# A two-tile attention and feed-forward kernel on eight cores: every step of its four compute engines in another order

### Which function is being tuned?

```python
x = x + L0_attn(L0_cond(x, cond))           # 8 heads of 8, Wqk and Wv 64 wide, Wo
h = L0_cond2(x, cond)                       # grouped conv, 9 taps, plus bias per entry
x = x + L0_ffn(h)                           # layernorm(h@lat -> fc2  +  relu(h@up)**2 @ down); up 512x1024
...
x = x + L1_attn(L1_cond(x, cond))           # layernorm, quantize, q/k/v, rope, softmax, quantize, Wo
z = L1_cond2(x, cond)                       # 32x32 mix per entry
# 16 experts of 56, the best two by z @ gate_w.T; u and g are 896x512
x = x + ((silu(z @ g.T) * (z @ u.T)) * share_of_expert) @ d.T
```

### What was edited?

TensorE now takes the first feed-forward of both tiles in one go: `conv:1` ahead of `latgate:0`, all four `up` parts ahead of `down:0`, then `mix1:0`, and `down:1` between `mix1:0` and `turnx:0`, so ahead of the whole second attention but `mix1:0`. In the last feed-forward `u` stands ahead of `g` for most parts. In the first attention both tiles' steps alternate, and `latw` steps and other fillers have new places. The other engines' lists are in the order that goes with it, many banks are others, and the unused matmuls are 87 in other places instead of 80 (13 of them ahead of `attb`, 7 ahead of `mix1:0`, 11 ahead of `turnk:0`, 8 ahead of `vrep1:0`). Three waits are added, for steps that could rely on an earlier one's wait in the order before. The work of each step is the same.

```diff
--- before.py
+++ after.py
@@ -86,39 +86,41 @@
     "sync": """
         z:0 z:1""",
     "gpsimd": """
-        weight.0 weight.1 weight.2 weight.3 weight.4 weight.5 weight.6 phase:0 gates hp:0 weight.7 weight.8 weight.9
-        weight.10 weight.11 weight.12 weight.13 weight.14 weight.15 weight.16 weight.17 norm0:0 hp:1 norm1:0
-        weight.18 weight.19 weight.20 weight.21 weight.22 weight.23 weight.24 norm0:1 weight.25 norm1:1 weight.26
-        weight.27 weight.28 weight.29 weight.30 weight.31 weight.32 weight.33 weight.34 silu.0:0 weight.35 weight.36
-        weight.37 weight.38 silu.1:0 weight.39 weight.40 silu.0:1 weight.41 silu.1:1""",
+        weight.0 weight.1 weight.2 weight.3 weight.4 phase:0 weight.5 gates weight.6 weight.7 weight.8 weight.9
+        weight.10 weight.11 weight.12 hp:0 weight.13 weight.14 weight.15 weight.16 weight.17 weight.18 hp:1 norm0:0
+        norm1:0 weight.19 weight.20 weight.21 weight.22 norm0:1 weight.23 weight.24 weight.25 norm1:1 weight.26
+        weight.27 weight.28 weight.29 weight.30 weight.31 weight.32 weight.33 silu.0:0 weight.34 weight.35 weight.36
+        weight.37 weight.38 weight.39 silu.1:0 weight.40 silu.0:1 weight.41 silu.1:1""",
     "scalar": """
-        gelu.0 gelu.1 attexp ctx latw.0 rows.0 latw.1 y0:0 identb y0:1 q0:0 latw.2 q0:1 rows.1 soft0:0 latw.3 weight.0
-        weight.1 rows.2 weight.2 wide0:0 turnp0:0 sum0:0 soft0:1 weight.3 weight.4 gates phase:0 wide0:1 weight.5 weight.6
-        weight.7 weight.8 weight.9 hp:0 sum0:1 turnp0:1 hs:0 weight.10 weight.11 f:0 weight.12 weight.13 sq.0:0
-        phase:1 weight.14 weight.15 fs:0 weight.16 weight.17 sq.1:0 hp:1 gs.0:0 ternary.0 hs:1 gs.1:0 ternary.1
-        ternary.2 ternary.3 f:1 sq.0:1 sq.1:1 xqT:0 fs:1 weight.18 gs.0:1 weight.19 weight.20 gs.1:1 weight.21
-        weight.22 weight.23 weight.24 weight.25 qT1:0 weight.26 soft1.0:0 weight.27 v1:0 weight.28 pT1.0:0 xqT:1
-        weight.29 soft1.1:0 weight.30 pT1.1:0 wide1:0 weight.31 sum1:0 weight.32 weight.33 weight.34 v1:1 qT1:1 oqT:0
-        soft1.0:1 soft1.1:1 pT1.0:1 pT1.1:1 weight.35 wide1:1 zs:0 weight.36 sum1:1 weight.37 silu.0:0 oqT:1 choose:0
-        weight.38 weight.39 silu.1:0 zs:1 weight.40 choose:1 weight.41 silu.0:1 es.0:0 silu.1:1 es.1:0 es.0:1 es.1:1""",
+        gelu.0 gelu.1 attexp latw.0 rows.0 y0:0 y0:1 q0:0 q0:1 weight.0 soft0:0 weight.1 soft0:1 latw.1 wide0:0
+        turnp0:0 rows.1 weight.2 sum0:0 wide0:1 latw.2 weight.3 turnp0:1 rows.2 sum0:1 ctx weight.4 weight.5 latw.3
+        phase:0 hp:0 phase:1 gates hs:0 weight.6 weight.7 hp:1 weight.8 weight.9 hs:1 weight.10 weight.11 ternary.0
+        weight.12 sq.0:0 ternary.1 weight.13 weight.14 sq.1:0 f:0 weight.15 weight.16 gs.0:0 fs:0 weight.17 ternary.2
+        identb gs.1:0 ternary.3 weight.18 weight.19 f:1 weight.20 weight.21 sq.0:1 sq.1:1 fs:1 weight.22 gs.0:1
+        weight.23 gs.1:1 xqT:0 weight.24 weight.25 weight.26 qT1:0 soft1.0:0 v1:0 weight.27 xqT:1 soft1.1:0 pT1.0:0
+        wide1:0 pT1.1:0 sum1:0 weight.28 weight.29 weight.30 qT1:1 weight.31 weight.32 weight.33 v1:1 oqT:0 soft1.0:1
+        soft1.1:1 pT1.0:1 weight.34 pT1.1:1 wide1:1 zs:0 weight.35 sum1:1 choose:0 oqT:1 silu.0:0 zs:1 weight.36
+        weight.37 weight.38 choose:1 weight.39 silu.1:0 weight.40 es.0:0 silu.0:1 es.1:0 weight.41 es.0:1 silu.1:1
+        es.1:1""",
     "vector": """
-        soft share mixw.0 product.0 mixw.1 rowlow.0 product.1 product.2 latw.0 latw.1 k0:0 k0:1 soft0:0 v0:0 latw.2 latw.3 sum0:0 vb0:0
-        soft0:1 o0:0 x1:0 v0:1 sum0:1 rowlow.1 rowlow.2 mixw.2 vb0:1 mixw.3 magnitude.0
-        magnitude.1 magnitude.2 magnitude.3 o0:1 hs:0 magnitude.4 magnitude.5 gs0:0 magnitude.6 x1:1 magnitude.7 magnitude.8 magnitude.9 fs:0
-        scales gs.0:0 hs:1 gs.1:0 clamp.0 clamp.1 norm0:0 clamp.2 gs0:1 norm1:0 quant1:0 clamp.3 fs:1 gs.0:1 gs.1:1
-        rope:0 km1:0 norm0:1 soft1.0:0 norm1:1 quant1:1 soft1.1:0 vb1:0 sum1:0 rope:1 o1:0 km1:1 quant2:0 soft1.0:1
-        soft1.1:1 x3:0 vb1:1 sum1:1 zs:0 o1:1 quant2:1 silu.0:0 choose:0 x3:1 zs:1 silu.1:0 choose:1 silu.0:1 es.0:0
-        es.1:0 silu.1:1 es.0:1 es.1:1 z:0 z:1""",
+        soft share mixw.0 product.0 mixw.1 rowlow.0 product.1 mixw.2 latw.0 k0:0 k0:1 v0:0 soft0:0 product.2 soft0:1
+        sum0:0 vb0:0 v0:1 sum0:1 o0:0 vb0:1 latw.1 x1:0 o0:1 rowlow.1 latw.2 mixw.3 rowlow.2 x1:1 latw.3 magnitude.0
+        magnitude.1 magnitude.2 magnitude.3 magnitude.4 hs:0 magnitude.5 magnitude.6 magnitude.7 magnitude.8
+        magnitude.9 gs0:0 scales hs:1 clamp.0 gs.0:0 fs:0 gs0:1 clamp.1 clamp.2 gs.1:0 clamp.3 norm0:0 fs:1 gs.0:1
+        gs.1:1 norm1:0 quant1:0 norm0:1 rope:0 km1:0 norm1:1 soft1.0:0 quant1:1 soft1.1:0 vb1:0 sum1:0 rope:1 o1:0
+        km1:1 quant2:0 soft1.0:1 soft1.1:1 x3:0 sum1:1 vb1:1 zs:0 o1:1 quant2:1 choose:0 silu.0:0 x3:1 zs:1 choose:1
+        es.0:0 silu.1:0 silu.0:1 es.1:0 es.0:1 silu.1:1 z:0 es.1:1 z:1""",
     "tensor": """
-        hidden.0@0 hidden.1@1 logits@2 latw.0@3 attb@4 turned@5 latw.1@6 ctx@7
-        mix0:0@0 mix0:1@1 qk0:0@2 latw.2@3 vt0:0@6 qk0:1@0 latw.3@5 score0:0@7 vrep0:0@1 turnp0:0@2 score0:1@3 val0:0@6 sum0:0@5 out0:0@0 vt0:1@7 phase:0@1 turnp0:1@2
-        vrep0:1@3 conv:0@6 sum0:1@5 hturn:0@0 val0:1@7 out0:1@1 latgate:0@2 up.0:0@4 phase:1@3 turnf:0@0 up.1:0@5
-        conv:1@6 bitsum@7 turns.0:0@2 turns.1:0@3 hturn:1@1 down:0@4 latgate:1@0 mix1:0@1 up.0:1@2 up.1:1@3
-        turns.0:1@4 turnx:0@5 turnf:1@6 turns.1:1@7 kv1:0@0 q1:0@1 down:1@2 turnk:0@3 turnq:0@4 score1.0:0@5 mix1:1@6
-        vrep1:0@7 turnp1.0:0@0 score1.1:0@1 turnx:1@2 kv1:1@3 q1:1@4 turnp1.1:0@5 val1:0@6 sum1:0@7 turnk:1@0
-        turno:0@1 turnq:1@2 vrep1:1@3 score1.0:1@4 score1.1:1@5 turno2:0@6 out1:0@7 turnp1.0:1@0 turnp1.1:1@1
-        cmix:0@2 val1:1@3 sum1:1@4 gate1:0@5 turno:1@6 g.0:0@7 turno2:1@0 u.0:0@1 out1:1@2 g.1:0@3 cmix:1@4 u.1:0@5
-        gate1:1@6 turng.0:0@7 g.0:1@0 turng.1:0@1 u.0:1@2 u.1:1@3 turng.0:1@4 g.1:1@5 down1:0@6 turng.1:1@7 down1:1@0""",
+        hidden.0@0 hidden.1@1 logits@2 attb@3 turned@4 latw.0@5 latw.1@6 mix0:0@7 mix0:1@0 qk0:0@1 qk0:1@2 vt0:0@7
+        score0:0@0 ctx@5 score0:1@1 latw.2@2 vrep0:0@7 turnp0:0@0 vt0:1@4 sum0:0@1 turnp0:1@7 val0:0@0 vrep0:1@4
+        out0:0@1 sum0:1@0 val0:1@4 latw.3@7 phase:0@6 out0:1@0 conv:0@5 phase:1@1 hturn:0@4 conv:1@2 latgate:0@6
+        hturn:1@3 bitsum@0 up.0:0@7 up.1:0@5 latgate:1@1 up.0:1@4 turns.0:0@2 turnf:0@0 turns.1:0@3 up.1:1@7 down:0@5
+        turns.0:1@6 turnf:1@2 turns.1:1@0 mix1:0@3 down:1@1 turnx:0@4 kv1:0@7 q1:0@5 turnk:0@2 mix1:1@6 turnq:0@0
+        score1.0:0@3 score1.1:0@4 vrep1:0@1 turnx:1@5 turnp1.0:0@2 q1:1@0 turnp1.1:0@3 kv1:1@7 sum1:0@6 val1:0@5
+        turnk:1@4 turno:0@1 turnq:1@2 score1.0:1@3 score1.1:1@6 turno2:0@0 vrep1:1@5 out1:0@4 turnp1.0:1@2
+        turnp1.1:1@7 cmix:0@1 val1:1@0 sum1:1@3 u.0:0@6 turno:1@4 gate1:0@2 g.0:0@7 turno2:1@5 u.1:0@1 out1:1@3
+        turng.0:0@0 cmix:1@4 g.1:0@2 gate1:1@5 g.0:1@7 u.0:1@6 u.1:1@3 turng.1:0@4 g.1:1@5 turng.0:1@0 down1:0@2
+        turng.1:1@1 down1:1@7""",
 }
 
 MIXED = ((0, (0,)), (0, (1,)), (1, (0, 1)), (2, (0, 1)))
@@ -127,9 +129,8 @@
 
 
 SPIN_TEXT = """
-    hidden.0 7 hidden.1 4 logits 3 latw.0 6 vrep0:0 4 val0:0 4 out0:0 3 vt0:1 1 hturn:0 4 out0:1 2 hturn:1 1 mix1:0 5
-    turns.1:1 2 score1.0:0 3 mix1:1 5 vrep1:0 3 turnx:1 4 kv1:1 3 val1:0 2 turnk:1 2 turno:0 3 turno2:0 1 out1:0 3
-    turnp1.1:1 2 turno2:1 2 cmix:1 1"""
+    hidden.0 7 hidden.1 4 logits 4 attb 13 hturn:0 2 mix1:0 7 kv1:0 4 turnk:0 11 score1.0:0 4 vrep1:0 8 turnx:1 3
+    q1:1 2 sum1:0 5 turno:0 4 score1.0:1 4 turnp1.1:1 3 turng.0:0 2"""
 
 
 def steps(text):
@@ -962,6 +963,8 @@
                               start=False, stop=(q == Q - 1))
                 last.then_inc(S[name], 1)
             elif name == "vt0":
+                pe.wait_ge(S["p3_in"], 16)
+                after(pe, S, "y0", i)
                 for q in range(Q):
                     last = mm(bank(name, i)[:, 0:HE0], y[:, i, q * P:(q + 1) * P], qkv[:, q, P:P + HE0],
                               start=(q == 0), stop=(q == Q - 1))
@@ -1033,6 +1036,7 @@
                                   (latgate[0][:, q, :], latgate[1][:, q, :]), q == 0, q == Q - 1)
                 last.then_inc(S["latgate"], 1)
             elif name == "up":
+                after(pe, S, "hs_low", i)
                 if i == 0 and n == 0:
                     lows(pe, 4)
                 for q in range(Q):
@@ -1141,6 +1145,7 @@
                 last.then_inc(S["gate1"], 1)
             elif name in ("g", "u"):
                 first = GW if name == "g" else UW
+                after(pe, S, "zs_low", i)
                 if i == 0 and n == 0:
                     lows(pe, 13 if name == "g" else 17)
                 for q in range(Q):
```

### What did one profiled run look like?

The page is one execution under the profiler, slowest core; times in us unless marked ns, Lnnn a source line. Parts: engine busy times, 40 slices in busy tenths (PEclk is TensorE's granted clock), DMA queues, the critical chain, the costliest instruction groups (busy, mean ns, idle before and its releaser), DMA issues.

```text
span 157.5 us, 2287 instructions; the slowest of 8 cores (152.8 to 157.5 us)
## 1 busy us (share of the span) xinstructions
PE 146.7 (93%) x831; PEld 112.5 (71%) x835; DVE 92.8 (59%) x211; ACT 66.5 (42%) x139; POOL 61.8 (39%) x70
## 2 busy tenths in 40 slices
PE   6999799999989999999999886899989999999991
PEld 5877688558457768868688564667678779998780
DVE  1012922838988135789874989999938336821431
ACT  3150422574835889513772242862762151303010
POOL 7000000195799980041098435583000079440200
PEclk9999968999999999999999999999999999999999
DMA  5899999836406663000026233174000002000011
GB/s 123 217 300 304 316 343 324 288 98 188 139 12 239 165 219 121 0 2 0 0 80 175 99 117 117 19 225 156 4 2 0 0 0 71 0 0 0 4 67 67
DMA packets 6843, 18.10 MB, mean 115 GB/s; under 512 B 560, under 2 KB 1200, under 8 KB 6832
## 3 DMA queue, kind: packets, MB, share of 16 engines
q1 hardware_dynamic: 6832, 17.96, 36.9%
HBM read 17.43 MB, written 0.52 MB: 114 GB/s over the span
## 4 chain that ended last, share of the span: by engine, by line
PE 55%; DVE 19%; POOL 13%; issue 8%; ACT 3%; DVEq 0%; POOLq 0%; ACTq 0%
POOL w_low L381 10%; PE psum L176 9%; PE psum L178 9%; PE psum L177 9%; PE psum L892 8%; PE psum L950 2%; PE psum L961 2%; DVE inverse_sums L710 2%; DVE arena L797 1%; DVE psum L610 1%; ACT arena L414 1%; PE psum L898 1%; PE psum L940 1%; PE psum L1072 1%; DVE arena L611 1%
## 5 line engine op out<-in xcount | busy, mean ns | idle before, releaser
L381 POOL TENSOR_TENSOR w_low<-stage,w_high 128x512 fp32r<-128x512 f32 (+2 forms) x42 | 49.6, 1217 | 39.1 <-ACT w_high L414 39.0
L892 PE MATMUL psum<-ones 128*128 128x512 f32 x80 | 30.0, 493 | 1.4 <-POOL ones L358 1.4
L414 ACT ACTIVATE w_high<-stage 128x512 fp32r<-128x512 f32 (+2 forms) x42 | 23.3, 593 | 5.9 <-DMA stage<-in_g 2.5
L176 PE MATMUL psum<-w_high,h_split 128*128 128x448 f32 (+2 forms) x56 | 21.7, 388 | 0.0
L178 PE MATMUL psum<-w_high,h_split 128*128 128x448 f32 (+2 forms) x56 | 20.3, 363 | 0.0
L892 PEld LDWEIGHTS psum<-ones 128*128 128x128 f32 x80 | 16.3, 224 | 5.5 <-issue 1.9
L177 PE MATMUL psum<-w_low,h_split 128*128 128x448 f32 (+2 forms) x56 | 20.3, 362 | 0.0
L414 ACT ACTIVATE arena<-psum 128x512 f32<-128x512 f32 (+3 forms) x22 | 11.2, 516 | 20.0 <-PE psum L884 6.1
L408 POOL TENSOR_TENSOR arena<-arena,choice 128x448 f32<-128x448 f32 x4 | 3.7, 937 | 29.1 <-DVE choice L843 19.2
L176 PEld LDWEIGHTS psum<-w_high,h_split 128*128 128x128 f32 x56 | 10.6, 189 | 1.9 <-issue 0.8
L176 PE MATMUL psum<-w_high,inner_split 128*128 128x512 f32 x30 | 11.9, 395 | 0.0
(11 more groups left out here) (202 smaller groups left out, 266.5 us busy)
## 6 DMA issues: line engine op xcount, KB each, us to landing
bit_stage<-in_bits SPq DMA_DIRECT2D x1, 2560.0 KB, 22.9
stage<-in_up SPq DMA_DIRECT2D x4, 512.0 KB, 14.0
stage<-in_down SPq DMA_DIRECT2D x4, 512.0 KB, 3.4
stage<-in_g SPq DMA_DIRECT2D x4, 448.0 KB, 3.4
stage<-in_u SPq DMA_DIRECT2D x4, 448.0 KB, 3.3
stage<-in_d SPq DMA_DIRECT2D x3, 512.0 KB, 3.6
tables<-in_pack SPq DMA_DIRECT2D x1, 706.0 KB, 12.1
tables<-in_pack SPq DMA_DIRECT2D x1, 566.0 KB, 23.5
```

The lines of the kernel that those rows point to most:

```text
L176: pe.matmul(out, lhs[0], rhs[0], start=start, stop=False)
L381: g.tensor_tensor(low, src, f32(high), ALU.subtract).then_inc(w_low, 1)
L414: copy = lambda dst, src, **k: a.activation(dst, src, ACT.Copy, **k)
L892: mm(bank(name, i, n), ones[:, 0:P], ones[:, :], start=True, stop=True)
```

### What were the times without the change?

| | us |
|---|---|
| median of 3 runs | 160.79 (159.26 to 161.86) |
| the profiled execution | 159.18 |
| its span on the slowest core (cores: 152.8 to 157.5) | 157.5 |
| TensorE busy in it, unused matmuls included | 146.7 (93%) |
| VectorE / ScalarE / GpSimd busy | 92.8 / 66.5 / 61.8 |

### What was expected?

TensorE bounds until down:1 ends, VectorE through the second attention, then TensorE again. Terms -4 + 3.2 - 1.2 + 0.5 = -1.5 us, with perhaps 1 us more from the u/g hand-over, gave 158.3 us; range 154.3 to 162.3.

### What happened to the run time?

New time over old: 0.973, so faster.

The kernel takes 154.87 us (median; 154.57 to 154.98) against 160.96 us for the one before on the same chips (159.26 to 161.86): ratio 0.973, 95% interval 0.968 to 0.978, so 2.7% faster. The span of the slowest core fell from 157.5 to 153.3 us.

A forecast was written before the change was run, and what follows sets the result against it.

The forecast's parts named there:

- Which engine bounds which stage: Whole span: TensorE from first feed-forward to the end of down:1, VectorE through second attention, TensorE from 116 us to the end.
- `down:1` ends about 4 us earlier: First feed-forward: phase:1 and conv:1 replace unused matmuls, three steps move behind down:1, which ends near 82 us, not 86.
- `down:0` waits at most 1 us for the casts: First feed-forward: GpSimd's casting released down:0 at 58.4 us; now later, down:0 should wait little, up to 1 us.
- `rope:0` costs 3.2 us, the earlier `norm0:1` gives 1.2 back: VectorE's second attention: rope:0 falls behind down:1, plus 3.2 us; norm0:1 no longer waits behind km1:0, about minus 1.2 us.
- 1 us from the hand-over to `u` and `g`: Last feed-forward: u first leaves the tanh and choice of experts more room; fewer stalls may give 1 us more.
- 0.5 us for the unused matmuls ahead of `attb`: Early in the kernel: the 13 unused matmuls ahead of attb may cost 0.5 us.
- The way to slower, `hs:0` 3 us later: First attention: tiles in step delay hs:0, late weight.6/weight.7 casts hold up.0:0: 164 us; slower by over 2% had 0.17.

### Why was the prediction right, and where its terms were off?

Forecast were 158.3 us (154.3 to 162.3), against 160.79 before, with chances of 0.41 for faster by over 2%, 0.42 for within 2% and 0.17 for slower. Measured were 154.87 us, 2.7% faster; the forecast itself was 1.6% faster and leaned to neither of the first two. The direction and the main trade held (an earlier `down:1` against a later `rope:0`). The gain was larger than the sum, 6.1 us between the medians and 4.2 us between the spans of the profiled executions instead of 2.5, and the time lies only 0.6 us above the lower end of the range; one term of the sum was too small, and one was wrong. Step by step:

- **Which engine bounds which stage: right.** Behind the change TensorE fills the first feed-forward (busy 36.3 of 36.8 us) and the last one (37.9 of 38.0), and VectorE the second attention (30.0 of 32.0 us).
- **`down:1` ends about 4 us earlier: right in sign, too small.** It ended at 80.07 us on the slowest core instead of 86.11, so 6.0 us earlier, and 5.6 us earlier on two cores with a like start. The mis-sized term is the first attention. The prediction let it take in `phase:1` and `conv:1` (3.8 us of matmuls) at a loss of up to 1 us. With both tiles' steps in alternation it took in `phase:1` and about half of `conv:1` and became shorter, 26.07 instead of 28.56 us. Room was there: 6.0 us of unused matmuls and 2.0 us without any before, 0.7 and 0.4 us after. `latgate:0` started at 43.1 instead of 45.7 us.
- **`down:0` waits at most 1 us for the casts: about right, with the casts later than it took them to be.** It waited 0.26 us on the slowest core of the profiled execution, where the granted clock was reduced, and 1.4 us at full clock with `g` ahead of `u`. The prediction read the casts' end, 58.44 us, as what released `down:0`; before, that was 0.4 us ahead of its first matmul, with no wait between. In the new kernel the casts end at 60.89 us, 2.4 us later, and there they are what it waits for.
- **`rope:0` costs 3.2 us, the earlier `norm0:1` gives 1.2 back: right.** From the end of `down:1` to the end of `zs:0` it is 32.1 instead of 30.0 us, +2.1 against +2.0 forecast. Moving only `down:1` back behind `q1:0` (with two of VectorE's steps and the unused matmuls to suit) showed the other side of this trade: `rope:0` is hidden again and the second attention 3.9 us shorter, but TensorE has nothing to do while VectorE normalizes and quantizes tile 0, the feed-forward stage is 9.9 us longer, and the kernel took 161.61 us.
- **1 us from the hand-over to `u` and `g`: wrong.** The last feed-forward took 38.04 instead of 38.27 us, and with `g` ahead of `u` again 38.01 (153.93 us in all).
- **0.5 us for the unused matmuls ahead of `attb`: the delay was larger, its cost not.** `attb` started 1.0 us later than before on the slowest cores. Without those matmuls it started 3.1 us earlier, but TensorE then ran at its lower clock level for longer (eight matmuls 3.78 instead of 1.99 us), and the kernel took 154.14 us, against 153.93 on the same chip with these matmuls and `g` ahead of `u`.
- **The way to slower, `hs:0` 3 us later: did not happen.** `hs:0` was done at 42.45 instead of 45.57 us on the slowest cores.

**The main cause of the outcome.** Two changes that bring nothing alone bring 2.7% together, which the prediction added up as if each stood by itself. The first packs both tiles' first attention and moves `phase:1` and `conv:1` ahead of the feed-forward. It makes the feed-forward's first inputs 1.7 us earlier on cores with a like start, but takes 3.8 us of matmuls away from the time in which the last weights of `down:0` are cast (load, ScalarE's high part, GpSimd's low part), and its lists make these casts later: they end at 58.52 instead of 56.28 us. With the new first attention and the old feed-forward order, at full clock, TensorE issued 24 unused matmuls, waited 0.88 us and started `down:0` 0.05 us behind the cast: 159.82 us, ratio 1.004 (1.000 to 1.007). The second change, both tiles' up products ahead of `down:0` and `down:1` behind `mix1:0`, gives that wait useful work, but makes VectorE's stage 3.3 us longer by `rope:0` and `km1:0`; with the old first attention it took 162.39 us, ratio 1.021 (1.014 to 1.028), of which about 1.6 us are waits where that test joins the two orders. Together the tile-1 products fill the wait for the casts (0.3 to 0.6 us of it are left on seven of the eight cores, none on the other), and the 5.2 us that the feed-forward stage loses and the 2.5 us of the first attention outweigh the 3.3 us: 154.87 us, ratio 0.973.

What stays open is the share of single placements inside the first attention (fewer unused matmuls, `out0:1` ahead of `conv:0`, `latw` as filler), which no run took apart, and what the new first attention would do alone with the casts where they stood before. Of the 6.1 us between the medians, 3.8 us are shown on two cores with a like start and a clock of 0.99 or more, and 4.2 us on the slowest cores of the two profiled executions (157.5 and 153.3 us); the rest is that the profiled execution of the kernel before was its fastest (159.18 us, median 160.96). The granted clock has a small share in the 4.2 us. On the slowest core before it was at 0.50 from 21 to 24 us, and the first attention took 30.21 us there instead of 28.56; on the new kernel's slowest it was at 0.81 from 53 to 67 us, and the feed-forward stage took 37.66 us instead of 36.80. The difference, 0.8 us, is an estimate from these four.

The Trainium skill, in "PSUM — Partial Sum Buffer", section "Engine vs sequencer instructions", says that the queues of ScalarE, VectorE and GpSimd are strict FIFO and that matmuls complete in program order. By that rule the place of a step in its engine's list decides what it blocks. The trace agrees: with the new first attention and the old feed-forward order, ScalarE's square of `up.1:0` stood behind two casts whose data had not come, and TensorE, whose next matmuls needed it, stood still for 5.3 us.

### What carries over to other kernels?

Where a stage is close behind a supply chain (here 0.6 us behind the last weight cast), finishing the work ahead of it earlier gives next to nothing until other work is moved into the wait; and look at what the new order does to the chain itself (here its end came 2.2 to 3.9 us later). Judge two such reorderings together, by which wait ends last at the joint, and not by adding their single gains. A gap that a second engine leaves (6 us of normalizing and quantizing here) wants one product of its length: with only unused matmuls in it the kernel was 6 us longer by its stages. Here the product whose result the other engine needs next filled it well; other products were not compared in that place.

### What did the runs show of the hardware that was not expected?

- **TensorE reaches its upper level at two different times, and the slowest core follows the later one.** Seven unused 128x512 matmuls from 1.38 us took 3.35 us, 0.48 us each. On some cores the next four took 1.17 us (0.29 each, from 5.0 to 5.5 us on), on others 2.05 us, and these reached 0.23 us each only behind 11 us, without a mark in the row of the granted clock (1.00). Such a core ends later with the same program: in the new kernel at 151.5 to 153.3 us against 149.1 for the one core that was early. Which cores are late changes from execution to execution: two of eight in the profiled one of the kernel before, seven of eight in that of the new kernel. The page "TensorE: Matmul & The Clock Gate" of the Trainium skill, section "What's actually happening", has the throttled state as the default and activity as what releases it; the trace agrees in that all cores begin at the lower level and leave it after work.
- **After 2 to 3 us without a matmul the granted clock was at 0.50** (54 to 64 us with the new first attention and the old feed-forward order) and stayed there for 10 us, although TensorE worked again from 57 us on. Keeping it at work with 24 unused matmuls, and ScalarE's square earlier, took the ratio from 1.020 to 1.004.
- **In the profiled execution of the new kernel the granted clock was reduced on every core in the busiest feed-forward stretch**, with no idle time ahead: to 0.81 from 51 to 53 us on, until about 58 us on the cores of one die, and until 65 to 67 us on those of the other. (Over the whole span it was 0.976 to 0.993 on every core in all four executions.) Core 2 by stretch:

```profile
55.00:60.00 5.00, 5.00 (x25) 0.81 0.47 110
60.00:65.00 5.00, 4.74 (x18) 0.81 0.54 169
```

  The same feed-forward order on another chip had 1.00 there and a stage of 36.77 us; at a mean of 0.97 it took 36.80 on core 5, where `down:0` waited less for the casts (0.50 instead of 1.27 us), and on the core shown 37.66. The Trainium skill, in "TensorE: Matmul & The Clock Gate", section "Seeing it yourself", tells of a peak-current limiter that takes a die to 13/16 of the clock once three of its cores run dense matmuls; 13/16 is 0.81, and the trace agrees with that figure; how many cores it takes, no run here shows.
